# A macaron block on one core: constants kept on chip, batch 0 loaded in the combine stage, bias on GpSimd, first slots reordered, 71 tiles

## What was changed

- **Constants.** They get places that last for the whole program. The first dispatch loads them: four that the first steps need (`s_w0`), then eleven (`s_w`), and SyncE holds the larger part of x back until those are there. Behind its weight loads SyncE loads everything that attention, combine and the second dispatch want (27 DMAs, `s_late`). The loads at the start of f1c, attention and f2d, and the waits for them, go.
- **First batch.** Batch 0's 21 loads for attention (`load_batch`) are issued in the last four steps of f1c, and attention's first four outputs are loaded back for f2d when batch 12 is done.
- **First slots.** In both dispatches the first pair is normalized before the second wait for constants, its indices are made before any work for later batches, and that work follows; TensorE makes three projections at once in f2d and one pair later ones earlier. The 16 filler matmuls at the start of f2d go.
- **Bias.** The projection's bias is no longer a matmul; GpSimd adds it to the residual in attention, once for each batch.
- **Queries in pairs.** GpSimd builds the weight tiles of two queries with one instruction on 128 partitions for each of the two kinds (`SK`, `SR`, ring of NS = 4 pairs). For odd queries the keys lie in partitions 64 to 127 and the relative part in 0 to 63, so keys, queries and windows are loaded twice, the odd ones shifted by one. TensorE's order for odd queries is relative part first.
- **Experts.** ET = 71; tokens, destinations and results have rings of eight, loads go four steps ahead, and the loop's body holds eight steps.

The core of the diff:

```diff
-ET = (TOPK * TOK) // TR + E
+ET = (TOPK * TOK) // TR + E - 1
...
-NS = 8
+NS = 4
...
                 sp.dma_start(XR[:, 8:24, :], xv[:, 8:24, :]).then_inc(s_xa[1], 16)
+                sp.wait_ge(s_w, 16 * NW)
                 sp.dma_start(XR[:, 24:64, :], xv[:, 24:64, :]).then_inc(s_xa[2], 16)
             else:
-                for k in range(4):
-                    load_attention(k)
                 for k in range(2):
                     load_weights(k)
...
+            if first:
+                late = [(K[k], T[t]) for k, t in (("wo", "WoT"), ("bob", "bo"), ("wq", "WqT"), ("wk", "WkT"), ("wv", "WvT"),
+                                                  ("bq", "bq"), ("bk", "bk"), ("bv", "bv"), ("mask", "maska"),
+                                                  ("maskp", "maskp"), ("sel", "sumsel"))]
+                for dst, src in late:
+                    sp.dma_start(dst[:], src).then_inc(s_late, 16)
+                for a in range(A8):
+                    off = L - 1 - (NQ - 1) - NQ * a
+                    for p0 in (a * HD, 64 + a * HD):
+                        sp.dma_start(K["relw"][p0:p0 + HD, :], T["relT"][:, off:off + RELW]).then_inc(s_late, 16)
+                sp.wait_ge(s_late, 16 * (len(late) + 2 * A8))
             sp.wait_ge(s_wd, 16)
...
-            dve.wait_ge(s_w, 16 * NW)
-            cv(copy(trib[:], tri[:]))
-            cv(copy(onesb[:], ones[:]))
+            normalize(0)
+            normalize(1)
+            if first:
+                dve.wait_ge(s_w, 16 * NW)
+                cv(copy(trib[:], tri[:]))
+                cv(copy(onesb[:], ones[:]))
+            cv(copy(run[:], erow[:]))
+            cv.hold()
             dve.wait_ge(s_sp, 1)
             copy(spare[:, :, D].bitcast(U32), sto[:]).then_inc(s_sp, 1)
...
+            def next_stats(s, k):
+                if add_attention:
+                    add_attn(s)
+                stats(s)
+                low(k)
+                for j in range(JT):
+                    aggr(s, j)
+
+            def best(p, ch):
+                lg = psL[:, 0:JP * E].rearrange("p (j e) -> p j e", e=E)
+                wait(dve, (s_lg, 2 * p + 2))
+                ch(reduce_max(v[:, 0, :], lg, AX))
+                if p > 0:
+                    shared(2 * p - 1)
+                ch.hold()
+                ch(tt(z[:], lg, bc(v[:, 0, :]), ALU.subtract))
+
+            ch = Chain(dve, s_D)
+            best(0, ch)
+            choose(0, ch)
+            rows(0)
+            hidden(0)
+            next_stats(2, 0)
+            next_stats(3, 1)
+            for i in range(KR):
+                refine(1, i)
+            for p in range(1, PAIRS):
                 a, b, more = 2 * p, 2 * p + 1, p + 1 < PAIRS
...
+                ch = Chain(dve, s_D, KD * p)
                 normalize(a)
                 normalize(b)
-                if p > 0:
-                    hidden(a - 1)
-                    shared(a - 2)
+                hidden(a - 1)
+                shared(a - 2)
                 if more:
...
+                for dst, src in ((ident, "ident"), (gam, "gamma"), (bet, "beta"), (rT, "routerT")):
+                    act.dma_start(dst[:], T[src]).then_inc(s_w0, 16)
+                for dst, src in ((w8, "w8"), (tri, "tri"), (ones, "ones"), (erow, "erow"), (sto, "spareto"), (tid, "tid"),
+                                 (sgT, "shG"), (suT, "shU"), (sdT, "shD"), (lower, "lower"), (tau, "tau")):
...
+                if p == 0:
+                    high(a)
+                    high(b)
...
-            pe.wait_ge(s_v, 1)
-            keep_busy(16)
-            pe.wait_ge(s_w, 16 * NW)
+            if first:
+                pe.wait_ge(s_v, 1)
+                keep_busy(16)
+                pe.wait_ge(s_w0, 16 * NW0)
...
-                nc.tensor.matmul(psE[:], ones[0:1, :], bo[:].unsqueeze(1).broadcast_to([1, JT, D]), start=True,
-                                 stop=False, skip_group_check=True)
                 for j in range(JT):
-                    t = nc.tensor.matmul(psE[:, j, :], Os[s % 4][:, j * P:(j + 1) * P], wo[:], start=False,
-                                         stop=j == JT - 1, skip_group_check=True)
+                    t = nc.tensor.matmul(psE[:, j, :], Os[s % 4][:, j * P:(j + 1) * P], wo[:], start=True, stop=True)
                 t.then_inc(s_o, 1)
 
+            def wait_busy(p):
+                wait(pe, (s_D, KD * p + 2))
+                keep_busy(8)
+                wait(pe, (s_ex, p + 1))
+                keep_busy(8)
+                wait(pe, (s_D, KD * p + 10))
+                keep_busy(8)
+
             if add_attention:
-                for s in range(2):
...
             for p in range(PAIRS):
                 a, b, more = 2 * p, 2 * p + 1, add_attention and p + 1 < PAIRS
@@ -695,22 +729,21 @@
                 transposes(b)
                 logits(a)
                 logits(b)
-                if more:
-                    oproj(a + 2)
                 if p > 0:
+                    if more:
+                        oproj(b + 2)
                     down(a - 1)
+                if first and p == 0:
+                    pe.wait_ge(s_w, 16 * NW)
                 gate_up(a)
-                if more:
+                wait_busy(p)
+                ranks(p)
+                if p == 0 and more:
                     oproj(b + 2)
-                wait(pe, (s_D, KD * p + 2))
-                keep_busy(8)
-                wait(pe, (s_ex, p + 1))
-                keep_busy(8)
-                wait(pe, (s_D, KD * p + 10))
-                keep_busy(8)
-                ranks(p)
...
-        LOOP = (4, ET - 4)
+        LOOP = (8, ET // 8 * 8)
...
-                wait(sp, (s_tx, s.n(off - 3)), (s_to, s.n(off - 3)))
-                sp.dma_start(Xs[q][:], xd[bass.ds(row * TR, TR), :].rearrange("(g p) d -> p g d", p=P)
+                wait(sp, (s_tx, s.n(off - XR8 + 1)), (s_to, s.n(off - XR8 + 1)), (s_ld[q], 16 * s.lap(off)))
+                sp.dma_start(Xs[s.slot(off, XR8)][:], xd[bass.ds(row * TR, TR), :].rearrange("(g p) d -> p g d", p=P)
                              ).then_inc(s_ld[q], 16)
 
-            for k in range(2):
-                load(Step(0, k), 0)
+            for k in range(FAR):
+                load(Step(0, k, XR8), 0)
 
             def emit(s):
-                if s.on(2, ET):
-                    load(s, 2)
...
+def load_batch(sp, K, b, tiles, sem, which):
+
+    KT, QA, QB, VT = tiles
+    rec = K["rec"]
+
+    def halves(at):
+        return rec[b, :, at:at + L].rearrange("(c p) n -> p c n", c=2)
+
+    qa = QA[:].rearrange("p c a t -> p c (a t)")
+    qb = QB[:].rearrange("p c h t -> p (c h) t")
+    for k in which:
+        if k < 2:
+            sp.dma_start(KT[64 * k:64 * k + 64, :, :], halves(L)).then_inc(sem, 16)
+        elif k == 2:
+            sp.dma_start(qa[0:64], halves(0)).then_inc(sem, 16)
+        elif k == 3:
+            sp.dma_start(qa[64:128, :, 0:L - 1], halves(0)[:, :, 1:L]).then_inc(sem, 16)
+        elif k < 4 + 2 * A8:
+            a = (k - 4) // 2
+            p0 = a * HD
+            src = rec[b, :, a * NQ:(a + 1) * NQ].rearrange("(h d) t -> d h t", d=HD)
+            if k % 2 == 0:
+                sp.dma_start(qb[64 + p0:64 + p0 + HD], src).then_inc(sem, 16)
+            else:
+                sp.dma_start(qb[p0:p0 + HD, :, 0:NQ - 1], src[:, :, 1:NQ]).then_inc(sem, 16)
+        else:
+            sp.dma_start(VT[:], rec[b, :, 2 * L:3 * L]).then_inc(sem, 16)
 
 
...
-            run_steps(sp, 0, NB + 3, 4, NB - 4, emit)
+            run_steps(sp, 0, NB - 4, 4, NB - 4, emit)
+            for n in range(NB - 4, NB + 3):
+                emit(Step(n // 4, n % 4))
+                if not last and n < NB:
+                    if n == NB - 4:
+                        sp.wait_ge(s_st[0], 16)
+                    load_batch(sp, K, 0, (K["KT0"], K["QA0"], K["QB0"], K["VT0"]), K["s_in0"], range(n % 4, 21, 4))
...
+                if b == B - 4:
+                    for k in range(4):
+                        sp.dma_start(K["Os"][k][:], otd[k]).then_inc(K["s_os"][k], 16)
...
+                for t in range(0, NQ, 2):
+                    u = (b * NQ + t) // 2
+                    if u >= NS:
+                        pool.wait_ge(s_sc, 2 * (u - NS) + 2)
+                    qk = QA[q][:, :, :, t].unsqueeze(2).broadcast_to([P, 2, A8, A8])
+                    nc.gpsimd.tensor_tensor(SK[u % NS][:], qk, mk, ALU.mult).then_inc(s_ex, 1)
+                    qr = QB[q][:, :, :, t].unsqueeze(3).broadcast_to([P, 2, A8, A8])
+                    nc.gpsimd.tensor_tensor(SR[u % NS][:], qr, mr, ALU.mult).then_inc(s_ex, 1)
+                    G = (b * NQ + t) // GT - 1
                     if t % GT == XT and G >= 0:
-                        spread(G, n + 1)
-                        pool.wait_ge(s_x, G + 1)
-            spread(B * NG - 1, B * NQ)
+                        spread(G)
+                    if t == NQ // 2:
+                        x = XR[:, JT * b:JT * b + JT, :]
...
```

(16 more changed lines are left out.)

251 lines of the change are left out of this document (103 added, 148 removed).

## The computation

```python
x = x + 0.5 * _L0_ffn_ref(_layernorm(x), ...)      # mixture of experts
x = x + _L0_attn_ref(_layernorm(x), ...)           # attention, 16 heads of 8
x = x + 0.5 * _L0_ffn_ref(_layernorm(x), ...)      # the same experts again

def _L0_ffn_ref(x, ...):                           # 8 experts of width 384, top 2
    normed = layernorm(xt) * ln_gamma + ln_beta
    probs = softmax(normed @ router_w.T)
    gates = softmax(top_k(probs, 2))
    out = sum over the two chosen experts of gate * swiglu(normed, expert)
    return out + swiglu(normed, shared expert of width 128)

def _L0_attn_ref(x, ...):
    qk = q @ k.T / sqrt(8) + q @ rel_emb[distance]
    return softmax(qk) @ v @ Wo.T + bo
```

## Where the time went without the edit

| | us |
|---|---|
| median of 3 runs (2429.33 to 2432.16) | 2429.71 |
| the profiled execution: device time / span of its trace | 2430.2 / 2428.4 |
| f1 dispatch, experts, combine | 0 to 211, to 495, to 601.5 |
| attention | 601.5 to 1861.7 |
| f2 dispatch, experts, combine | to 2096, to 2380, to 2428 |
| busy: TensorE, VectorE, GpSimd, ScalarE | 2129.9, 1913.8, 1546.5, 1263.9 |
| TensorE's mean granted clock, share of full speed | 0.939 |

### Its profile

How to read it: one execution, slowest core, us unless ns; L and a number is a source line. 1 busy time by engine, 2 the same in 40 slices (tenths; PEclk the granted TensorE clock), 3 DMA queues, 4 the chain that set the end, 5 groups by cost and what they waited for, 6 DMA issues and landing times. The chain is left out here.

```text
span 2428.4 us, 66717 instructions
## 1 busy us (share of the span) xinstructions
PE 2129.9 (88%) x23312; PEld 1269.6 (52%) x23313; DVE 1913.8 (79%) x3649; ACT 1263.9 (52%) x3000; POOL 1546.5 (64%) x2904
## 2 busy tenths in 40 slices
PE   7944999945799999999999999999997788499990
PEld 4624999922244444444444444444443555499990
DVE  5842666667699999999999999999995566466666
ACT  3422555524466666666666666666663223255550
POOL 3774656521677777777777777777773367456650
PEclk7976999988899999999999999999998899799995
DMA  4241222255301111011100111001001133222227
GB/s 147 74 92 52 71 70 73 62 177 180 53 2 24 24 24 24 2 24 24 24 20 6 24 23 24 17 9 24 7 6 64 55 92 87 70 71 71 71 64 214
DMA packets 151992, 136.19 MB, mean 56 GB/s; under 512 B 35205, under 2 KB 128646, under 8 KB 151494
## 3 DMA queue, kind: packets, MB, share of 16 engines
q1 hardware_dynamic: 128128, 94.99, 15.2%
q0 software_dynamic: 17408, 35.82, 4.5%
q10 hardware_dynamic: 6214, 2.11, 0.5%
HBM read 71.87 MB, written 60.98 MB: 55 GB/s over the span
## 5 line engine op out<-in xcount | busy, mean ns | idle before, releaser
L1186 PE MATMUL ps_scores<-keys,stat 64*64 64x512 f32 x4096 | 967.9, 601 | 30.9 <-POOL stat L1144 23.9
L1197 PE MATMUL ps_scores<-rel_windows,stat 64*64 64x512 f32 x4096 | 967.4, 601 | 0.0
L1275 ACT ACTIVATE probs<-ps_scores,neg_max 128x512 f32<-128x512 f32 x1024 | 696.0, 684 | 455.7 <-DVE neg_max L1248 454.5
L1248 DVE TENSOR_REDUCE neg_max<-ps_scores 128x2 f32<-128x1024 f32 x512 | 615.2, 1202 | 41.5 <-PE ps_scores L1197 31.0
L1229 DVE STREAM_TRANSPOSE probs_T<-probs 128x1024 f32<-128x1024 f32 x512 | 628.7, 1228 | 4.5 <-ACT probs L1275 4.5
L1142 POOL TENSOR_TENSOR stat<-queries,mask_block 64x128 f32<-64x128 f32 x1024 | 479.6, 468 | 225.4 <-PE ps_scores L1197 141.0
L1186 PEld LDWEIGHTS ps_scores<-keys,stat 64*64 64x64 f32 x4096 | 276.4, 132 | 541.3 <-issue 209.5
L1144 POOL TENSOR_TENSOR stat<-queries,mask_block 64x128 f32<-64x128 f32 x1024 | 438.0, 428 | 76.8
L1165 PEld LDWEIGHTS ps_values<-probs_T,values_diag 128*32 128x32 f32 x8192 | 209.8, 110 | 207.6 <-issue 204.5
L1165 PE MATMUL ps_values<-probs_T,values_diag 128*32 128x128 f32 x8192 | 277.8, 277 | 2.9 <-DVE probs_T L1229 2.9
L1197 PEld LDWEIGHTS ps_scores<-rel_windows,stat 64*64 64x64 f32 x4096 | 255.2, 131 | 1.0 <-issue 0.8
(11 more groups left out here) (266 smaller groups left out, 3183.8 us busy)
## 6 DMA issues: line engine op xcount, KB each, us to landing
qkv_record<-f1c_rec SPq DMA_DIRECT2D x16, 768.0 KB, 3.8
f1x_Xs<-dispatched SPq DMA_DIRECT2D x72, 129.0 KB
f2x_Xs<-dispatched SPq DMA_DIRECT2D x72, 129.0 KB
f1c_Y<-expert_out SPq DMA_DIRECT2D x32, 256.0 KB, 4.3
f2c_Y<-expert_out SPq DMA_DIRECT2D x32, 256.0 KB, 3.9
keys<-qkv_record SPq DMA_DIRECT2D x16, 256.0 KB
queries<-qkv_record SPq DMA_DIRECT2D x16, 256.0 KB
queries<-qkv_record SPq DMA_DIRECT2D x128, 32.0 KB
```

The lines of the kernel that those rows point to most:

```text
L1186: m = nc.tensor.matmul(out, SQ[n % NS][0:64, h, :, :].rearrange("p h a -> p (h a)"), KT[q][0:64, h, :], start=True, stop=False)
L1197: m = nc.tensor.matmul(out, SQ[n % NS][64:128, h, :, :].rearrange("p h a -> p (h a)"), R[64:128, w0:w0 + L], start=False, stop=True)
L1248: nc.vector.reduce_max(nmx[U % NPAIR][:], psS[U % NPAIR][:], AX, negate=True).then_inc(s_mx, 1)
L1275: nc.scalar.activation(Pr[s][:, n % 2, :], psS[s][:, n % 2, :], ACT.Exp, bias=nmx[s][:, n % 2:n % 2 + 1], accum_out=rs[:, G % 2, tt:tt + 1 ...
```

## On the chip

| | before | after |
|---|---|---|
| median, us | 2429.52 (2428.63 to 2432.16, 4 runs) | 2361.19 (2359.22 to 2364.81, 4 runs) |
| profiled execution: device time / span | 2430.2 / 2428.4 | 2359.22 / 2357.1 |
| busy: TensorE, VectorE, GpSimd | 2129.9, 1913.8, 1546.5 | 2092.9, 1911.4, 1084.8 |
| TensorE's mean granted clock | 0.939 | 0.942 |

What follows compares the result with a forecast made beforehand. Stages have different limits: GpSimd's stores in dispatch, TensorE in experts, a VectorE-ScalarE-TensorE loop in attention. 7.4 + 3.7 + 2.8 + 15.6 + 27.0 + 3.7 = 60.2 us off 2430.2 gives 2370.0, as median 2369.5; range 2345 to 2391.

Steps and rivals of the forecast that it cites:

- First dispatch: First dispatch: normalizing starts sooner, first store 8.0 us earlier, less a 0.6 us stall at pair two; gain 7.4 us.
- Tiles: Both experts' stages: 71 tiles, one step fewer on a full TensorE, gain 3.7 us each; ring and loads-ahead zero.
- Combine: Start of the first combine: six weight loads leave SyncE's queue ahead of the first expert rows, gain 2.8 us.
- Start of attention: Stage's start to TensorE's first score: 16.7 us shrink to about 1.1 with everything loaded, gain 15.6 us.
- Steady attention: Attention's loop of VectorE, ScalarE and TensorE: GpSimd's halved work frees nothing, gain zero, bounds -8 and +12.
- rival A: Attention: GpSimd does hold TensorE at weight loads, so 27 us more are gained, 2342.5; chance 0.08.
- Rival C: Attention's odd queries: relative part first bares one weight load per query pair, 67 us slower, 2436.5; chance 0.08.
- Bias on GpSimd: Attention: GpSimd's new bias add, once a batch, takes at most 1.6 us and is hidden by its ring.
- Second dispatch: Second dispatch: first store at 1889.5 instead of 1912.85, a 4.8 us stall at pair two, last store 27.0 us sooner.
- Rival B: Both dispatches: gains given back at pair two, 5.5 us in the first and 8 in the second, 2383; chance 0.12.
- Rival D: Stage borders: the change doesn't act, everything saved there is waited for elsewhere; chance 0.02.
- The signs: Timeline marks, among them first store near 28 us, attention still 1230 us; wrong if VectorE's attention pace left 2.41 us a pair.

Runs made afterwards that it cites:

- the square: Kernel before and changed kernel, each with keys first or relative part first in odd queries: a batch 76.69 and 76.44 us (before), 76.75 and 76.39 (changed).
- the run with late outputs: Changed kernel with attention's first four outputs loaded at the start of the second dispatch again, not in attention: 2364.2 us, +3.0.

## Looking back

### Why the prediction held, point by point

**First dispatch** (7.4, measured 8.4). First store 27.05 where I had 28.1. The row maxima came at 18.24 (18.2); from there to the store it took 8.8 us, not 9.9. Counting nothing for the two rounds of statistics was right: without them the mask is there 1.1 us sooner after the maxima (4.6 instead of 5.7 us), but the ranks stand behind the fillers in both kernels. The 24 fillers took 4.85 us before and 4.06 in after; in the eight traces with this order and these fillers they took 4.06 to 5.34, and the first store came at 27.05 to 28.57 with them. The granted clock over them was 1.00 in after and 0.75 in the trace with 5.34. So 28.1 lies inside them, and the 1.0 us that after was sooner belongs to its execution, not to a term of the sum. The stall of 0.6 was 0.2.

**Tiles** (3.7 each). Right as a price. That the first stage differs by 4.5 is the clock's rise in single executions, shown by the run with 72 tiles in its place; the second's 4.7 is within what executions differ by.

**Combine** (2.8): from the experts' last down matmuls to the first addition 14.65 us instead of 16.68, so 2.0; 0.8 of the 2.8 did not arrive, and no run follows it. **Start of attention** (15.6): 16.7 us became 1.0, which is 15.7, as written, and putting the loads back gave 14.0 of it back. The loads in the combine cost nothing of their bound of 0 to 3; the net of 15.0 holds 0.7 us by which the combine's own steps differ from trace to trace.

**Steady attention** (0, measured 6.8) is the term that was mis-sized. The reasons against rival A stand: GpSimd's pace is worth nothing. Rival C had the wrong sign: I looked at the odd queries' order only for its quadrants. The failed step is "TensorE's order for odd queries keeps the alternation; zero". It left out who waits for the result: VectorE idled 18.2 us in 1000 ahead of its maxima, 9.6 of them put down to the scores, so there was something to win, and the trace of before could have told it. The order gives 4.9 us by the square (16 batches of 0.30 to 0.31), the steady gain was 4.8. GpSimd's halved work is none of it.

Another 1.3 us lie between the first score and the first maximum (7.1 to 5.75 us). The kernels with the old order (5.8), with a slow GpSimd (5.1) and with batch 0 loaded in attention (5.5) keep them, the kernel before with the new order does not (6.9). So they come with the tiles' new places, and the rows agree: with the keys of queries 0 and 1 on different halves, nine matmuls of the opening take the time that six took before (a longer stretch of the timeline than the one shown above, so that more of them stand in one row):

```profile
588.29 2.79 PE L1230 MATMUL ps_scores<-c_KT,stat_keys 64*64 64x512 f32 x9 [6.31 <-POOL stat_rel L1186]
```

The last 0.7 stand in the last batch: from its first maximum to the last score it is 73.7 us before, 72.6 after, 72.9 in the changed kernel with keys first and 73.5 in the kernel before with the new order, so most of it does not come with the order either. I had both at nothing.

**Bias on GpSimd.** Bounded at 1.6 us, it is 1.27, and hidden. The estimate of 1.1 that I scaled from the Trainium skill, "GPSIMD Engine Reference", section "Performance versus the Vector engine", was 0.17 low. An addition of 128x512 is 1272 ns where a product of 128x128 is 476 or 429, depending on its operands' pattern. The number of partitions costs nothing, as assumed: 468 and 428 ns on 64, 476 and 429 on 128.

**Second dispatch** (27.0, measured 29.3). Start to first store 26.5 (27.8): the first projection found TensorE still at its high level (1.13 us for eight matmuls; 2.05 in other traces, where it had fallen). From the first projection to the second add it is 4.1 us where I had 4.9, and 5.0 in the trace with 72 tiles, where the projection took 2.05. The first store came 25.1 to 27.5 us after the stage's start in seven traces with this order: 27.5 with the projection at 2.05, so 1.0 of the 1.3 under 27.8 is the execution's. The stall was 3.3, not 4.8. The split of the start (10 for constants, 2.7 for outputs) is the run with late outputs. After pair two GpSimd sets the pace at 21.1 to 21.5 us a pair, as written.

**Rival B** (gains given back at pair two) did not happen in the first dispatch, and took 3.3 us in the second; with fillers and stall removed, 9.6 us more were to be had. Its 5.5 us for the first dispatch does not follow from the bound of 1 given for it (7.4 - 1 = 6.4). **Rival D** fails at both borders.

**The signs.** The first score 1.0 us after attention's first row, the last store of the first dispatch at 197.05, and a gap of 4.3 us behind 16 stores came as written. Two did not. Attention was to stay at 1230 us and took 1223: VectorE's pace moved from 2.396 to 2.387 us a pair of queries (the prediction had 2.41 for the pace before), a small move, but the kind that I had named as a sign of being wrong. And GpSimd was to be busy 55 to 60% in attention; it is 40%, as half of its 77% should have told me. The total stayed inside the range although attention's 6.8 us and the second dispatch's 2.3 both pulled it the same way.

### What to carry to other kernels

When two engines are each over 97% busy in a loop, ask of every reordering whose input it brings forward: the order of two matmuls in TensorE's queue was worth more than half of another engine's work (0.30 us a batch against at most 0.02). Fillers that keep a clock up stand in a queue like any other work; in front of a chain's next step they can delay it by nearly what they last (here the wait of 4.02 us fell to 0.59 without them). And a loop with two near bounds is tuned on both sides: smaller parts cost TensorE further switches, larger ones starve VectorE, so such a constant is moved only with both engines' idle columns in view.

### What the runs showed of the hardware

I had not expected that a further switch between the scores' matmuls and the values' costs as much as 0.21 us, nor that neighbours on the same half of the partitions cost so little: 64 more such pairs of neighbours in a batch were worth 0.06 us, about 1 ns each. TensorE's matmuls got shorter 3.8 us after the first gate matmul in one execution of the first experts and 5.3 us in another with the same instructions up to there, which moves the stage by 0.65 us; a difference of that size between two single traces is no effect of an edit. The same 24 fillers took 4.06 us at a granted clock of 1.00 and 5.34 at 0.75, and moved the first store by 1.5 us. GpSimd needs the same time for 64 and for 128 partitions (468 and 476 ns, 428 and 429).
